# Second layer of a gated attention and expert network: attention, routing and experts in one program part

**Profiler page.** One profiled execution on the slowest core, in us unless ns is written; L12 is line 12 of the kernel. 1 busy time (PEld: TensorE's weight loads), 2 busy tenths in 40 slices (PEclk: granted clock), 3 DMA queues, 4 the chain that ended last, 5 costly groups with the idle time before them and its releaser, 6 DMA issues. The chain is left out here.

```text
span 1477.9 us, 27400 instructions
## 1 busy us (share of the span) xinstructions
PE 1229.7 (83%) x8512; PEld 983.8 (67%) x8513; DVE 739.5 (50%) x2663; ACT 559.6 (38%) x1343; POOL 457.2 (31%) x879
## 2 busy tenths in 40 slices
PE   4699999999995999989999996465878854499991
PEld 3466667777654888888888995233656534499991
DVE  4687767777751688544122222366967722122212
ACT  2265656566661332333333331113545530133330
POOL 3334444444433344310000002557653122220004
PEclk9799999999997999999999998657989985799996
DMA  5768676666614900111111113552633204572103
GB/s 119 166 152 236 163 200 152 160 143 167 144 57 152 358 29 33 51 51 32 35 37 37 35 35 114 130 122 74 149 66 86 36 29 151 183 255 72 37 29 121
DMA packets 128725, 162.48 MB, mean 110 GB/s; under 512 B 15556, under 2 KB 113484, under 8 KB 123724
## 3 DMA queue, kind: packets, MB, share of 16 engines
q1 hardware_dynamic: 120184, 133.67, 34.0%
q0 software_dynamic: 8416, 27.27, 5.5%
HBM read 103.23 MB, written 55.19 MB: 107 GB/s over the span
## 5 line engine op out<-in xcount | busy, mean ns | idle before, releaser
L761 DVE CUSTOM_DVE_ANT_0 att_masked_scores<-att_S,Bm 128x256 bf16<-128x256 f32 x512 | 192.5, 419 | 68.3 <-PE att_S L507 54.2
L644 ACT ACTIVATE att_PT<-att_T 128x512 f32<-128x512 f32 x256 | 151.3, 595 | 93.5 <-PE att_T L526 84.5
L2383 ACT ACTIVATE moe_hT<-moe_H,moe_b 128x128 f32<-128x128 f32 x312 | 89.0, 368 | 194.6 <-PE moe_H L2298 194.0
L2298 PE MATMUL moe_H<-moe_aT,ff_w 128*128 128x128 f32 x1248 | 148.9, 279 | 6.4 <-DVE ff_w L2581 5.7
L2298 PEld LDWEIGHTS moe_H<-moe_aT,ff_w 128*128 128x128 f32 x1248 | 147.9, 195 | 9.4 <-DVE ff_w L2581 6.9
L2310 PE MATMUL moe_Z<-moe_W,moe_hT 128*128 x624 | 142.7, 382 | 0.8 <-DVE moe_z L2588 0.8
L2310 PEld LDWEIGHTS moe_Z<-moe_W,moe_hT 128*128 128x128 f32 x624 | 115.4, 190 | 15.6 <-issue 1.2
L507 PE MATMUL att_S<-L_KS,L_QS 96*128 96x256 bf16 x512 | 99.2, 276 | 21.7 <-DMA L_KS<-att_k_dram 16.6
L1348 POOL DMA_INDIRECT out_g<-yd,dest x32 | 31.2, 974 | 275.3 <-POOLq L52 266.6
L2588 DVE TENSOR_TENSOR moe_z<-moe_Z,moe_b 128x256 f32<-128x256 f32 x39 | 16.5, 424 | 196.3 <-PE moe_Z L2310 196.3
L526 PE MATMUL att_T<-L_QS,L_KS 99*128 99x256 bf16 x512 | 98.4, 273 | 0.0
(11 more groups left out here) (424 smaller groups left out, 2312.4 us busy)
## 6 DMA issues: line engine op xcount, KB each, us to landing
xd<-zero SPq DMA_DIRECT2D x14, 1280.0 KB
moe_W<-in_L_ffn_W SPq DMA_DIRECT2D x16, 1024.0 KB, 13.2
em_W<-in_L_ffn_W POOLq DMA_DIRECT2D x14, 1024.0 KB, 6.9
att_q_dram<-att_pq SPq DMA_DIRECT2D x16, 384.0 KB
att_k_dram<-att_pk SPq DMA_DIRECT2D x16, 384.0 KB, 2.6
L_QS<-att_q_dram SPq DMA_DIRECT2D x16, 384.0 KB, 4.8
L_KS<-att_k_dram SPq DMA_DIRECT2D x16, 384.0 KB, 8.0
moe_xs<-xd SPq DMA_DIRECT2D x39, 128.0 KB, 2.0
```

Source lines behind the costliest of these rows:

```text
L644: nc.scalar.activation(PT[:, h % 8, :], bankT[h % 2][:, :], ACT.Exp).then_inc(exp_done, 1)
L761: ins = nc.vector.tensor_tensor_reduce(masked_scores[:, h % 2, u, :], bankS[h % 2][:, u * SEQ:(u + 1) * SEQ], masks[m // B][0][:, u * SEQ: ...
L2298: ins = nc.tensor.matmul(bankH[half][:, f * P:(f + 1) * P], w1s[:, cc, g * P:(g + 1) * P], xT[:, s % 2, cc * P:(cc + 1) * P], start=(cc == ...
L2383: ins = nc.scalar.activation(eT[:, s % 2, g * P:(g + 1) * P], bankH[half][:, f * P:(f + 1) * P], ACT.Relu, bias=b1[:, bass.ds(e * NF + g, 1)])
```

**Starting point.**

| what | value |
|---|---|
| median of the timed runs | 1485.81 us |
| the profiled execution, its own time | 1479.61 us |
| its span | 1477.9 us |
| mean granted TensorE clock, share of full speed | 0.914 |
| PE busy | 1229.7 us (83%) |
| DVE busy | 739.5 us (50%) |
| ACT busy | 559.6 us (38%) |
| POOL busy | 457.2 us (31%) |

**Computes.**

```python
q, k = rotary(LN(x) @ Wq + bq), rotary(ctx @ Wk + bk)          # 16 heads of 16
attn = softmax(where(key_mask, q @ k.T / 8, -inf))
x = x + tanh(g_xattn[1]) * ((attn @ (ctx @ Wv + bv)) @ Wo + bo)
y = LN(x)
probs = softmax(y @ router_W + router_b)                        # 8 experts
e = argmax(probs)                                               # one expert for a token
h = relu(y @ W1[e] + b1[e])                                     # 256 -> 1024
x = x + tanh(g_ffn[1]) * probs[e] * (h @ W2[e] + b2[e])         # 1024 -> 256
```

**Modification.** The five parts of the second layer become one, `rotary_and_experts`. The logits, the choice, the rank and the weight of sequences 0 to 4 are computed between the heads of the attention, a few operations at fixed heads of a later sequence (`ROUTE_TASKS` and the `early` branches); those of 5 to 7 follow the last head. What is scattered is no longer a row of Y but a token's number and its weight, 8 bytes, into a list in DRAM of `REGION` entries for an expert; the rows of X and Y go to DRAM side by side (`keep_rows`). Each slot reads its 128 numbers, gathers 128 rows of 2 KB by them, computes, and scatters the sum to the output by the same numbers. Four of the 23 slots are formed from the full tiles of the first six sequences. The experts' matrices lie in memory that the attention used before, and are loaded as it comes free, from the fifth sequence on. `route_top`, `slot_table` and `routing_tiles` are there before the change too.

```diff
--- before.py
+++ after.py
...
+SLOTS1 = (T + (P - 1) * NE) // P
+EARLY_SEQUENCES1 = 6
+EARLY_SLOTS1 = (EARLY_SEQUENCES1 * SEQ - (P - 1) * NE) // P
+LATE_SLOTS1 = SLOTS1 - EARLY_SLOTS1
+REGION = T
+NOBODY = 1 << 20
+XS_ROOM = 4
...
+ROUTE_TASKS = {1: (("l", -3),), 5: (("n", -3),), 13: (("t", -2),)}
+DRAIN_TASKS = ("t", 5), ("l", 5), ("o", 31), ("n", 5), ("a", 7), ("z", 7), ("t", 6), ("l", 6), ("t", 7), ("l", 7), ("n", 6), ("n", 7)
...
+    W1, W2 = sb("W1", [P, NE, NC * FF]), sb("W2", [P, NE, NF, D])
+    w1s = sb("w1s", [P, 2, NC * FF])
...
+            "QS": stacks(W1[:, 4:7, :].rearrange("p e n -> p (e n)").bitcast(BF16)),
+            "KS": stacks(W2[:, 4:7, :, :].rearrange("p e f n -> p (e f n)").bitcast(BF16)),
...
-def rotary_pipeline(nc, tag, c, mem, X, Y, gate, yd, dest, weight):
+def rotary_and_experts(nc, tag, c, mem, X, Y, L, gate, yd, dest, weight, gate_f, ids_dram, rows_dram, out, w1_in, w2_in, b1_in, b2_in, wg_in, bg_in):
...
+            def keep_rows(n):
+                sp.wait_ge(normed, n + 1)
+                for k, src in ((0, Y), (1, X)):
+                    sp.dma_start(rows_dram[n * SEQ:(n + 1) * SEQ, k * D:(k + 1) * D].rearrange("(u p) d -> p u d", p=P), here(src, n)).then_inc(kept[n], 16)
+
+            def experts_here(first, last):
+                for e in range(first, last):
+                    sp.wait_ge(e_loaded[e], 32)
+                    sp.sem_inc(w_ready, 1)
+
+            def numbers(s):
+                row = nc.sync.value_load(rt["slot_row"][0:1, s:s + 1], min_val=0, max_val=NE * REGION - P)
+                if s >= XS_ROOM:
+                    sp.wait_ge(x_loaded[s % XS_ROOM], 16 * (s // XS_ROOM))
+                sp.dma_start(ids[:, s, :], ids_dram[bass.ds(row, P), :]).then_inc(i_loaded[s % XS_ROOM], 16)
...
+                if has(b - 2):
+                    keep_rows(b - 2)
...
+            sp.wait_ge(early_made, 1)
+            sp.wait_ge(scattered[0], 16 * NU * EARLY_ONES)
+            for s in range(EARLY):
+                numbers(s)
...
+            def turn_slot(s):
+                pe.wait_ge(x_loaded[s % XS_ROOM], 16 * (s // XS_ROOM + 1))
+                if s == 0:
+                    pe.wait_ge(max_done, ALL + 2)
+                else:
+                    pe.wait_ge(x_out, s)
+                for cc in range(NC):
+                    ins = nc.tensor.transpose(bankX[:, cc * P:(cc + 1) * P], xs[s % XS_ROOM][:, cc * P:(cc + 1) * P], ident[:, :])
+                ins.then_inc(x_turned, 1)
...
+            def up_slot(s):
+                pe.wait_ge(w1_ready, s + 1)
+                pe.wait_ge(x_out, s + 1)
+                matrix = w1s[:, s % 2, :].rearrange("p (c n) -> p c n", c=NC)
+                for half in range(2):
+                    if s == 0:
+                        pe.wait_ge(exp_done, ALL + 2)
+                    else:
+                        pe.wait_ge(h_out, 2 * (s - 1) + half + 1)
+                    for f in range(HF):
+                        k = half * HF + f
+                        for cc in range(NC):
+                            ins = nc.tensor.matmul(bankH[half][:, f * P:(f + 1) * P], matrix[:, cc, k * P:(k + 1) * P],
+                                                   xT[:, s % 2, cc * P:(cc + 1) * P], start=(cc == 0), stop=(cc == NC - 1))
+                    ins.then_inc(h_ready, 1)
...
+                    if h == 1 and early(b - 3):
+                        logits(b - 3)
+                    if h == 5 and early(b - 3):
+                        rank(b - 3)
+                    if h == 13 and early(b - 2):
+                        turn_router(b - 2)
...
+            turn_router(EARLY_ONES - 1)
+            values(QUADS * M - 1)
+            logits(EARLY_ONES - 1)
+            turn_out(QUADS * M - 1)
+            rank(EARLY_ONES - 1)
+            turn_heads(M - 1)
+            project_out(M - 1)
+            turn_router(M - 2)
+            turn_slot(0)
+            logits(M - 2)
+            turn_router(M - 1)
+            up_slot(0)
+            turn_slot(1)
+            logits(M - 1)
+            rank(M - 2)
+            up_slot(1)
+            rank(M - 1)
+            turn_slot(2)
+            for s in range(2, EARLY):
+                down_slot(s - 2, expert_of(s - 2))
+                up_slot(s)
+                if s + 1 < EARLY:
+                    turn_slot(s + 1)
+            down_slot(EARLY - 2, expert_of(EARLY - 2))
+            down_slot(EARLY - 1, expert_of(EARLY - 1))
+            turn_slot(EARLY)
+            for s in range(EARLY, SLOTS):
+                e = expert_of(s - 1) if s > EARLY else None
+                up_slot(s)
+                if s + 1 < SLOTS:
+                    turn_slot(s + 1)
+                if s > EARLY:
+                    down_slot(s - 1, e)
+            down_slot(SLOTS - 1, expert_of(SLOTS - 1))
...
+            def scatter(n):
+                pool.wait_ge(dest_done, n + 1)
+                pool.wait_ge(weighted, n + 1)
+                for u in range(NU):
+                    at = n * NU + u
+                    pool.indirect_dma_start(out=ids_dram, out_offset=bass.IndirectOffsetOnAxis(ap=place1[:, at:at + 1], axis=0),
+                                            in_=numbered[:, at, :], in_offset=None).then_inc(scattered[n >= EARLY_ONES], 16)
...
+            def rows_in(s):
...
+                pool.indirect_dma_start(out=xs[s % XS_ROOM], out_offset=None, in_=rows_here(rows_dram, s),
+                                        in_offset=bass.IndirectOffsetOnAxis(ap=ids[:, s, 0:1], axis=0),
+                                        bounds_check=T - 1, oob_is_err=False).then_inc(x_loaded[s % XS_ROOM], 16)
...
+            def rows_out(s):
+                pool.wait_ge(rows_done, s + 1)
+                pool.indirect_dma_start(out=out, out_offset=bass.IndirectOffsetOnAxis(ap=ids[:, s, 0:1], axis=0),
+                                        in_=xs[s % XS_ROOM][:, D:2 * D], in_offset=None,
+                                        bounds_check=T - 1, oob_is_err=False).then_inc(stored[s % XS_ROOM], 16)
...
+            def stacked_expert(e, m):
+                pool.wait_ge(s_ready, H * (m + 1))
+                pool.wait_ge(st_ready, H * (m + 1))
+                load_expert(pool, e)
...
+                if b == 4:
+                    first_expert()
+                if b == 5:
+                    second_expert()
+                    third_and_fourth_expert()
+                if b == 6:
+                    stacked_expert(4, M - 3)
+                if b == 3:
+                    pool.wait_ge(none_in, 16)
+                if 0 <= b - 3 < EARLY_ONES - 1:
+                    scatter(b - 3)
...
+            for s in range(EARLY):
+                rows_in(s)
+            scatter(M - 2)
+            scatter(M - 1)
+            rows_out(0)
+            rows_in(EARLY)
+            for s in range(1, SLOTS):
+                rows_out(s)
+                if s + EARLY < SLOTS:
+                    rows_in(s + EARLY)
...
+            def expert_matrix(s):
+                e = nc.vector.value_load(rt["slot_expert"][0:1, s:s + 1], min_val=0, max_val=NE - 1)
+                dve.wait_ge(w_ready, e + 1)
+                if s < 2:
+                    dve.wait_ge(pv_done, QUADS * M + 2)
+                else:
+                    dve.wait_ge(h_ready, 2 * (s - 1))
+                nc.vector.tensor_copy(w1s[:, s % 2, :], W1[:, bass.ds(e, 1), :].rearrange("p o n -> p (o n)")).then_inc(w1_ready, 1)
+
+            def slot_rows(s):
+                e = nc.vector.value_load(rt["slot_expert"][0:1, s:s + 1], min_val=0, max_val=NE - 1)
+                dve.wait_ge(y_ready, s + 1)
+                if s == 0:
+                    dve.wait_ge(b2_in_place, 16)
+                else:
+                    dve.wait_ge(rows_done, s)
+                nc.vector.tensor_tensor(ys[:, :], bankY[:, 0:D], b2[:, bass.ds(e, 1), :].rearrange("p o d -> p (o d)"), ALU.add).then_inc(y_out, 1)
+                dve.wait_ge(y_out, s + 1)
+                x_part = xs[s % XS_ROOM][:, D:2 * D]
+                nc.vector.scalar_tensor_tensor(x_part, ys[:, :], ids[:, s, 1:2].bitcast(F32), x_part, ALU.mult, ALU.add).then_inc(rows_done, 1)
...
+                    if h == 2 and early(b - 3):
+                        top_expert(b - 3)
+                        centre(b - 3)
+                    if h == 6 and early(b - 3):
+                        destinations(b - 3)
+                    if h == 10 and early(b - 3):
+                        expert_weights(b - 3)
...
-def router(nc, tag, c, Y, wg, bg, L):
...
-def route(nc, tag, c, L, Y, top, slots, xd, dest, weight, slot_expert, gate, em, w1_in, w2_in, b1_in, b2_in):
...
-def experts(nc, tag, c, slots, xd, yd, slot_expert, em, w1_in, w2_in):
...
+            row_stats(M - 2)
+            top_expert(EARLY_ONES - 1)
+            centre(EARLY_ONES - 1)
+            normalise(QUADS * M - 1)
+            destinations(EARLY_ONES - 1)
+            expert_weights(EARLY_ONES - 1)
+            early_table()
```

(148 more changed lines are left out.)

618 lines of the change are left out of this document (198 added, 420 removed).

**Predicted.** PE and DVE nearly fill the attention loop, PE bounds the experts, little runs between. Last exponential near 1202 us, 27 to slot 0, early slots to 1263, late 135, end 5: span 1403, time 1411 us (1393 to 1436).

**After the run.** Change in run time: -3.8%.

The changed kernel takes 1426.18 us (median of 4 runs, 1424.96 to 1427.34) against 1485.02 us before (4 runs): ratio 0.9619, 95% interval 0.9591 to 0.9647, faster. The profiled execution took 1426.52 us, its span is 1424.7 us, the mean granted clock 0.939 (before 0.914).

The account below looks back on a forecast made before the run.

Parts of the forecast that it names:

- main mechanism: Removes the sum at the end (31 us) and most of the 76 us between last exponential and first slot; 23 slots stay.
- The attention, forecast 8 us longer: Attention loop: added routing, about 4 us DVE and 2 us PE per sequence, partly in idle time; last exponential near 1202 us.
- From the last exponential to the first expert matmul, forecast 27 us: Before slot 0: choice and rank of sequence 5, early table, number scatter, their load, row gather; about 27 us, PE nearly idle.
- The early slots, forecast 34 us: Four slots at 7.1 us plus about 5 us lost at lower clock, ending near 1263 us; late table made under them.
- The late slots, forecast 135 us: Nineteen slots after the early ones, PE-bound at 7.1 us each: 135 us, to 1398 us.
- The end, forecast 5 us: After the late slots: the last sum and scatter take 5 us, giving a span of 1403 us.
- The rival, a clock that stays at 0.50: Expert slots: late gathers stop PE before each; 19 slots at 14.2 us add 135 us, giving 1546 us; slower 0.04.

**Why the prediction came out as it did.**

The forecast was 1411 us (1393 to 1436) from 1485.81 us; measured were 1426.18 us, ratio 0.9619. The time lies in the range. Direction and main mechanism hold; the gain was forecast at 75 us and is 59 us.

**The main cause of the gain** is that the routing and the loads of the experts' matrices run during the attention, so that little is left between its end and the first slot: 27.0 us in place of 75.3 us. With the routing of the first five sequences put behind the attention the kernel took 0.9783 of the time before, with the loads of six experts put behind 0.9838, with both 0.9945; the changed kernel takes 0.9619. So the new form by itself, one program part, slots that gather by numbers, scattered results and four early slots, is worth 0.55% as measured there, and the overlap 3.3% on top (the kernel before moved by 0.5% between these measurements, so the last digit is not firm). In the kernel with both behind the stretch from the last exponential to the first expert matmul takes 88.2 us. (That kernel is a somewhat hard comparison, so 3.3% is rather the upper side: it brings all eight experts' matrices ahead of the first slot, where the kernel before brought one.) The early slots have a part in the 27.0 us: held until all is routed, they make it 42.7 us and the ratio 0.9743. A second gain is the end, and it owes nothing to the overlap. The old sum over slots and its start left 29.8 us after the last expert matmul, and now there are 12.0 us; with routing and loads both behind the attention it is 11.3 us. How much of the rest the joining of the parts gave, apart from the gathers and scatters, no run shows.

Step by step, by spans (forecast 1403 us, measured 1424.7 us, 21.7 us off; the time is only 15.2 us off, since the forecast put 8 us between span and time, as the timed runs of before have, and the profiled execution of the changed kernel has 1.8 us):

- **Start, 4.2 us.** The attention's first exponential comes at 998.9 us in the profile after and 994.7 us in the one before, in code that the change leaves nearly alone. Over seven kernels with the same code there it lies between 992.6 and 998.9 us. The profiled execution of before, 1479.61 us, was itself quicker than the timed ones (1484 to 1488 us); a sum of spans that starts from its marks inherits that, and the 8 us between span and time were to make up for it.
- **The attention, forecast 8 us longer, is 11.7 us longer.** The step that failed is that only the operations of the routing were counted, and the loads of 12 MB were put at nothing. With neither in the loop it took 201.0 us, and 199.5 us in the kernel before; the routing alone makes it 9.0 us longer, near the 8 us of the forecast, the loads alone 6.0 us, both 10.2 us, each from one execution, where kernels with the same loop differ by 2 us. So a loop without the routing would have shown the missing term; with it, the size came out nearly right because the two do not add. The loads act through a transfer that is waited for: with the loads alone the keys of the last sequence land after 12.3 us, with neither after 7.6 us, and PE stands 9.4 us there and not 3.0 us. In the changed kernel it stands 5.2 us, with the routing alone 3.1 us.
- **From the last exponential to the first expert matmul, forecast 27 us, measured 27.0 us.** The number is right, but its parts were not worked out, so that it is exact is partly luck. The scatter of the numbers alone took 7.0 us, beside the loads of the last two experts; issued later, these let it land in 3.7 us, and the kernel was no faster (0.9620), as POOL's root of the last sequence then held up the gather.
- **The early slots, forecast 34 us, measured 34.5 us** (1237.1 to 1271.6 us), with the low clock at their start counted: the granted clock is 0.50 (1.2 GHz) in 1225 to 1235 us, 0.76 on average in 1235 to 1245 us, and 1.00 (2.4 GHz) in the 10 us behind.
- **The late slots, forecast 135 us, measured 141.2 us** (1271.6 to 1412.8 us). A slot takes 7.25 us and not 7.1 us, worth 3 us over 19 slots. It took 7.25 us in the kernel before too, from the start of one first product to the next; the forecast took 7.1 us from 259 matmuls in 37 us. The rest lies at the restart after the early slots, where PE waits 0.5 and 1.4 us and no second product overlaps, and at the two last slots. With the early slots held back until all is routed these waits were the same, so they do not come from the late routing.
- **The end, forecast 5 us, measured 12.0 us: the largest error.** The sum and scatter of the last slot are as forecast, the scatter is issued by 1415.6 us. From 1417.0 us on 7.7 us pass with no engine and no transfer at work, which the forecast did not count. Forty more semaphores to clear left it as it is (12.2 us), so a cost for each semaphore isn't the reason, and the reason is open.

The rival, a clock that stays at 0.50 since gathers come too late, did not come true: from 1308 to 1382 us the granted clock is 1.00 and PE is busy 74 of 74 us, and the gathers, issued slots ahead into four buffers, are not waited for there.

**What to carry to other kernels.**

Most of what was gained came from work of the next stage that found idle time on engines and DMA in the one before, and the rest from the end, where a sum over slots fell away. Price each such move by putting it back alone and together, since costs in the same loop need not add (9.0 and 6.0 us alone, 10.2 us together). When large loads are moved under a loop, look in that loop for the small transfer that PE waits for: here it was what the loads lengthened, though another engine issued them. And when a transfer on the chain is made faster, look for the next link that was hidden behind it, before the gain is counted.

**What the hardware showed that was not expected.**

- A 384 KB transfer from DRAM took 7.6 us to landing, and 12.3 us in the kernel that differs only in 1 MB loads of another issuer at the same time; a scatter of 128 eight-byte entries took 3.7 us, and 6.7 us beside such loads.
- After a last indirect scatter, 7.7 us pass until the span ends with nothing at work; 40 more semaphores in the part that ends do not lengthen that (12.2 against 12.0 us after the last matmul).
- Two indirect transfers for each slot, about 1 us of POOL each, and 0.5 us more of DVE, beside PE at 37.0 of 37 us: no cost to the matmuls that the rows show, a slot taking 7.25 us in both kernels.
